# Transposing finished sums with VectorE squares and DMA, in place of TensorE transposes

### What does this kernel compute?

```python
for e in range(E):                                   # four experts, two with a weight that is not zero
    h = gelu(context_c @ ew1[e] + eb1[e])
    out = out + w_be[:, e][:, None, None] * mask[e][None, :, None] * (h @ ew2[e] + eb2[e])
x = x + out + gelu(context_c @ sw1 + sb1) @ sw2 + sb2
w = scale * weight[:, :, :, 0] * y[:, None, :]       # y: the condition of each batch
w = w * rsqrt(sum(w * w, axis=2, keepdims=True) + 1e-08)
E = x.reshape(b, in_f, img_size)                     # 256 rows of 1024
x = x + einsum('boi,bil->bol', w, E).reshape(b, img_size, out_f)
```

### What was edited?

All four groups' finished sums are now transposed by VectorE within 32x32 squares (`turn_squares`, two instructions for each group). SyncE stores the turned tile to a DRAM scratch tensor and loads it back in four pieces, so that the squares come to their places (`move_squares`). TensorE's `turn` and `turn_last` go, and so do ScalarE's copies out of PSUM; `rows` now lands in SBUF. The mixing of the second group (`conv(1)`) is placed in step 10 before block 6 instead of block 1; that of the third (`conv(2)`) behind all products of the second layer, ahead of `mix_last`, and its result is added by VectorE among the last additions. The three groups' output leaves in the turned order of columns, and the host puts it in order.

```diff
+SQ = 32
+QUARTERS = P // SQ
+TURNS = [(0, 6), (1, 7), (3, 9), (2, 10)]
+TURN_OF_PART, TURN_OF_LAST = {0: 0, 1: 1, 2: 3}, 2
+RUN = IC * HALF // QUARTERS
...
-        rows = sb("rows", [P, IC, HALF])
-        last_sums = sb("last_sums", [P, RH, IC, D])
+        rows = sb("rows", [P, QUARTERS, RUN])
+        last_sums = sb("last_sums", [P, QUARTERS, RUN])
+        turned = sb("turned", [P, QUARTERS, RUN])
...
-        BANKS_READ_AT = {0: 7, 1: 8, 2: 10}
+        BANKS_READ_AT = {0: 7, 1: 9, 2: 10}
...
-            return {0: mlp[1], 1: mlp[0], 2: mlp[0]}[k][ic]
-
-        def t_all(k, ic):
-            return t_bank(k, ic)[:, 0:PARTS[k][2] * D]
+            return {0: mlp[1], 1: mlp[1], 2: mlp[0]}[k][ic]
...
-            return (hid if r == 0 else mlp[0])[oc][:, 0:D]
+            return (hid if r == 0 else mlp[1])[oc][:, 0:D]
+
+
+        last_hi, last_lo = x_hi[:, 0], x_lo[:, 0]
+        last_sum = turned[:].rearrange("p q f -> p (q f)").rearrange("p (i n) -> p i n", i=IC)
...
-            for k, (b, r, rs, _) in enumerate(PARTS):
+
+            def move_squares(m):
+                to = last_sums if m == TURN_OF_LAST else rows
+                sp.wait_ge(squares_turned, DC * (m + 1))
+                sp.dma_start(squares[m], turned[:]).then_inc(squares_stored, 16)
+                sp.wait_ge(squares_stored, 16 * (m + 1))
+                for of in range(QUARTERS):
+                    sp.dma_start(to[:, of], squares[m, SQ * of:SQ * (of + 1)].rearrange("a at f -> at a f")).then_inc(turn_landed, 16)
+
+            def store_part(k):
+                b, r, rs, _ = PARTS[k]
                 for oc in range(DC):
                     sp.wait_ge(y_ready, DC * k + oc + 1)
-                    sp.dma_start(out[b, oc, :, r * D:(r + rs) * D],
-                                 acc[:, 2 * b + r // RH, oc, in_rows(r, rs)]).then_inc(stored, 16)
+                    sp.dma_start(out[b, oc, :, r * D:(r + rs) * D], acc[:, 2 * b + r // RH, oc]).then_inc(stored, 16)
+
+            move_squares(0)
+            store_part(0)
+            move_squares(1)
+            move_squares(2)
+            store_part(1)
+            move_squares(3)
+            store_part(2)
...
-            def copy_rows(k):
-                _, r, rs, _ = PARTS[k]
-                to = in_rows(r, rs)
+            def high_rows(k):
+                act.wait_ge(turn_landed, 16 * QUARTERS * (TURN_OF_PART[k] + 1))
                 for c in range(IC):
-                    act.wait_ge(rows_in_psum, IC * k + c + 1)
-                    nc.scalar.activation(rows_hi[:, c, to], t_all(k, c), ACT.Copy).then_inc(rows_hi_ready, 1)
-                for c in range(IC):
-                    act.wait_ge(rows_ready, IC * k + c + 1)
-                    nc.scalar.activation(rows[:, c, to], t_all(k, c), ACT.Copy).then_inc(rows_copied, 1)
+                    nc.scalar.activation(quarters(rows_hi, c), by_quarter(rows, c), ACT.Copy).then_inc(rows_hi_ready, 1)
...
-            def keep_last_sums(_):
...
-                     (8, 5): [(copy_rows, 0)], (9, 5): [(copy_rows, 1)], (11, 1): [(keep_last_sums, 0)], (11, 5): [(copy_rows, 2)]}
+                     (8, 2): [(high_rows, 0)], (10, 3): [(high_rows, 1)], (11, 7): [(high_rows, 2)]}
...
+            def turn_squares(m, c):
+                grp, t = TURNS[m]
+                dve.wait_ge(acc_ready, DC * t + c + 1)
+                if m > 0:
+                    dve.wait_ge(squares_stored, 16 * m)
+                v.transpose(turned[:].rearrange("p m (i r c b) -> p c r i m b", i=IC, r=RH, c=DC)[:, c],
+                            acc[:, grp, c].rearrange("p (r i m a) -> p r i m a", r=RH, i=IC, m=QUARTERS)).then_inc(squares_turned, 1)
+
             def low_rows(k):
-                _, r, rs, _ = PARTS[k]
                 for c in range(IC):
                     dve.wait_ge(rows_hi_ready, IC * k + c + 1)
-                    v.tensor_tensor(rows_lo[:, c, in_rows(r, rs)], t_all(k, c), rows_hi[:, c, in_rows(r, rs)],
+                    v.tensor_tensor(quarters(rows_lo, c), by_quarter(rows, c), quarters(rows_hi, c),
                                     ALU.subtract).then_inc(rows_ready, 1)

             def add_rows(k):
                 b, r, rs, _ = PARTS[k]
-                at = in_rows(r, rs)
                 dve.wait_ge(norm_ready, 1)
-                dve.wait_ge(rows_copied, IC * (k + 1))
                 for c in range(DC):
                     dve.wait_ge(conv_ready, DC * k + c + 1)
-                    v.scalar_tensor_tensor(out=acc[:, 2 * b + r // RH, c, at], in0=t_bank(k, c)[:, 0:rs * D],
-                                           scalar=norm[:, b * DC + c:b * DC + c + 1], in1=rows[:, c, at],
+                    v.scalar_tensor_tensor(out=quarters(acc[:, 2 * b + r // RH], c),
+                                           in0=t_bank(k, c)[:].rearrange("p (q f) -> p q f", q=QUARTERS),
+                                           scalar=norm[:, b * DC + c:b * DC + c + 1], in1=by_quarter(rows, c),
                                            op0=ALU.mult, op1=ALU.add).then_inc(y_ready, 1)
...
-                     (8, 5): [(low_rows, 0)], (9, 0): [(add_rows, 0)], (9, 5): [(low_rows, 1)], (10, 0): [(add_rows, 1)],
-                     (11, 5): [(low_rows, 2)], (11, 7): [(add_rows, 2)]}
+                     (7, 4): [(turn_squares, 0, 0), (turn_squares, 0, 1)], (8, 5): [(low_rows, 0)], (9, 0): [(add_rows, 0)],
+                     (9, 1): [(turn_squares, 1, 0)], (9, 4): [(turn_squares, 1, 1)], (10, 4): [(low_rows, 1)],
+                     (10, 5): [(turn_squares, 2, 0)], (10, 6): [(turn_squares, 2, 1)], (10, 7): [(add_rows, 1)],
+                     (11, 2): [(turn_squares, 3, 0)], (11, 3): [(turn_squares, 3, 1)]}
...
-            dve.wait_ge(y_ready, DC * len(PARTS))
+            low_rows(2)
+            dve.wait_ge(turn_landed, 16 * QUARTERS * len(TURNS))
             for r in range(RH):
                 dve.wait_ge(last_rows_ready[r], 1)
                 for c in range(IC):
-                    dve.wait_ge(last_sums_ready, IC * r + c + 1)
-                    v.tensor_tensor(rows[:, c, last_cols(r)], last_rows(r, c), last_sums[:, r, c],
+                    sums = last_sums[:].rearrange("p q (i r c b) -> p i r q c b", i=IC, r=RH, c=DC)[:, c, r]
+                    v.tensor_tensor(last_sum[:, c, last_cols(r)].rearrange("p (c q b) -> p q c b", c=DC, q=QUARTERS),
+                                    last_rows(r, c).rearrange("p (c q b) -> p q c b", c=DC, q=QUARTERS), sums,
                                     ALU.add).then_inc(last_rows_added, 1)
                 for c in range(IC):
                     dve.wait_ge(last_rows_added, IC * r + c + 1)
                     dve.wait_ge(last_hi_ready, IC * r + c + 1)
-                    v.tensor_tensor(rows_lo[:, c, last_cols(r)], rows[:, c, last_cols(r)], rows_hi[:, c, last_cols(r)],
+                    v.tensor_tensor(last_lo[:, c, last_cols(r)], last_sum[:, c, last_cols(r)], last_hi[:, c, last_cols(r)],
                                     ALU.subtract).then_inc(last_lo_ready, 1)
+            add_rows(2)
...
-            def turn(k):
...
-            def turn_last(_):
...
-                    pe.wait_ge(last_sums_ready, IC * (r + 1))
+                    if r == 0:
+                        pe.wait_ge(y_ready, DC * 2)
+                    else:
+                        pe.wait_ge(gelu_ready, HC * T_LAST)
...
             def conv(k):
-                b, r, rs, _ = PARTS[k]
+                b, _, _, _ = PARTS[k]
                 pe.wait_ge(mod_ready, 1 + B)
-                pe.wait_ge(rows_copied, IC * (k + 1))
-                for i in range(IC):
-                    pe.wait_ge(rows_ready, IC * k + i + 1)
-                    for o in range(DC):
-                        os = slice(o * P, (o + 1) * P)
-                        last = product(t_bank(k, o)[:, 0:rs * D], mod_hi[:, b, i, os], mod_lo[:, b, i, os],
-                                       rows_hi[:, i, in_rows(r, rs)], rows_lo[:, i, in_rows(r, rs)], i == 0, i == IC - 1)
-                        if i == IC - 1:
-                            last.then_inc(conv_ready, 1)
-
-
-            bank_read = {2: (logits_ready, 1), 3: (coef_ready, 1), 9: (y_ready, DC), 10: (y_ready, 2 * DC)}
+                pe.wait_ge(acc_ready, DC * (BANKS_READ_AT[k] + 1))
+                for o in range(DC):
+                    os = slice(o * P, (o + 1) * P)
+                    for i in range(IC):
+                        pe.wait_ge(rows_ready, IC * k + i + 1)
+                        last = product(t_bank(k, o)[:], mod_hi[:, b, i, os], mod_lo[:, b, i, os],
+                                       rows_hi[:, i], rows_lo[:, i], i == 0, i == IC - 1)
+                    last.then_inc(conv_ready, 1)
+
+
+            bank_read = {2: (logits_ready, 1), 3: (coef_ready, 1), 9: (y_ready, DC)}

             after = {(2, 2): [(logits, 0)], (3, 1): [(spread_coef, 0)],
-                     (8, 6): [(turn, 0)], (9, 1): [(conv, 0)], (9, 6): [(turn, 1)], (10, 1): [(conv, 1)],
```

(73 more changed lines are left out.)

### Where does the old version spend its time?

One profiled execution on the slowest core, in us unless ns is written; L12 is line 12 of the kernel. 1 busy time (PEld: TensorE's weight loads), 2 busy tenths in 40 slices (PEclk: granted clock), 3 DMA queues, 4 the chain that ended last, 5 costly groups with the idle time before them and its releaser, 6 DMA issues.

```text
span 275.4 us, 3870 instructions
## 1 busy us (share of the span) xinstructions
PE 270.1 (98%) x1324; PEld 230.6 (84%) x1324; DVE 180.4 (66%) x381; ACT 118.6 (43%) x221; POOL 21.8 (8%) x63
## 2 busy tenths in 40 slices
PE   7899999999999999999999999999999999999995
PEld 7688888788788888888888888889999888888895
DVE  3695879463698389857468656459888655337374
ACT  3754242222555555353534422256625232475831
POOL 2400000258700000000100000000000000000000
PEclk9999999999999999999999999999999999999999
DMA  6940000004413402240000340000020020000022
GB/s 177 381 171 2 0 1 0 2 0 136 172 14 140 155 0 56 102 155 0 2 2 14 142 155 2 4 2 2 2 79 2 0 79 2 2 0 4 4 76 76
DMA packets 5503, 15.97 MB, mean 58 GB/s; under 512 B 1248, under 2 KB 2016, under 8 KB 4448
## 3 DMA queue, kind: packets, MB, share of 16 engines
q1 hardware_dynamic: 5184, 15.26, 15.6%
q10 hardware_dynamic: 288, 0.26, 0.3%
HBM read 13.42 MB, written 2.10 MB: 56 GB/s over the span
## 4 chain that ended last, share of the span: by engine, by line
PE 95%; DMA 2%; DVE 1%; SPq 0%; ACT 0%; issue 0%; DVEq 0%
PE mlp L750 16%; PE hid L750 16%; PE mlp L752 16%; PE mlp L751 16%; PE hid L751 15%; PE hid L752 15%; DMA w_raw<-in_w1s_dram 2%; PE mlp L786 1%; SPq L270 0%; DVE w_lo L645 0%; ACT w_hi L426 0%; DVE acc L739 0%; PE mlp L797 0%; DVE rows_lo L735 0%; PE hid L797 0%
## 5 line engine op out<-in xcount | busy, mean ns | idle before, releaser
L506 ACT ACTIVATE gelu<-hid,b 128x512 f32<-128x512 f32 x64 | 44.0, 689 | 90.1 <-PE hid L752 90.1
L714 DVE CAST h_hi<-gelu 128x512 fp32r<-128x512 f32 x88 | 37.5, 426 | 64.2 <-ACT gelu L506 63.8
L750 PE MATMUL hid<-x_hi,w_hi 128*128 128x512 f32 (+1 forms) x190 | 72.5, 382 | 0.8 <-DVE w_lo L645 0.8
L751 PE MATMUL hid<-x_lo,w_hi 128*128 128x512 f32 (+1 forms) x190 | 71.9, 378 | 0.0
L752 PE MATMUL hid<-x_hi,w_lo 128*128 128x512 f32 (+1 forms) x190 | 71.8, 378 | 0.0
L752 PE MATMUL mlp<-h_hi,w_lo 128*128 128x512 f32 (+1 forms) x176 | 66.3, 377 | 0.0
L750 PE MATMUL mlp<-h_hi,w_hi 128*128 128x512 f32 (+1 forms) x176 | 66.3, 377 | 0.0
L751 PE MATMUL mlp<-h_lo,w_hi 128*128 128x512 f32 (+1 forms) x176 | 66.3, 377 | 0.0
L716 DVE TENSOR_TENSOR h_lo<-gelu,h_hi 128x512 fp32r<-128x512 f32 x88 | 61.6, 700 | 3.0
L750 PEld LDWEIGHTS hid<-x_hi,w_hi 128*128 128x128 f32 x190 | 35.7, 188 | 7.5 <-DVE w_lo L645 1.2
L752 PEld LDWEIGHTS hid<-x_hi,w_lo 128*128 128x128 f32 x190 | 35.7, 188 | 6.2
(11 more groups left out here) (141 smaller groups left out, 203.8 us busy)
## 6 DMA issues: line engine op xcount, KB each, us to landing
w_raw<-in_w1e_dram SPq DMA_DIRECT2D x4, 1024.0 KB, 4.8
w_raw<-in_w2e_dram SPq DMA_DIRECT2D x4, 1024.0 KB, 4.9
acc<-in_xt_dram SPq DMA_DIRECT2D x3, 512.0 KB, 8.4
out_dram<-acc SPq DMA_DIRECT2D x6, 256.0 KB, 2.1
w_raw<-in_w1s_dram SPq DMA_DIRECT2D x3, 256.0 KB, 6.3
w_raw<-in_w2s_dram SPq DMA_DIRECT2D x1, 768.0 KB, 7.9
acc<-in_xt_dram SPq DMA_DIRECT2D x2, 256.0 KB, 3.3
out_dram<-acc SPq DMA_DIRECT2D x3, 128.0 KB, 2.0
```

Source lines behind the costliest of these rows:

```text
L506: nc.scalar.activation(gelu[:, n % G_RING], hid_bank(n)[:], ACT.Gelu_apprx_tanh, bias=by).then_inc(gelu_ready, 1)
L714: v.tensor_copy(h_hi[:, n % H_RING], gelu[:, n % G_RING]).then_inc(h_hi_ready, 1)
L750: nc.tensor.matmul(to, s_hi, m_hi, start=first, stop=False)
L751: nc.tensor.matmul(to, s_hi, m_lo, start=False, stop=False)
```

### How fast was the old version?

| | before |
|---|---|
| median of 3 runs | 276.24 us |
| profiled execution, its own time | 277.21 us |
| profiled execution, span | 275.4 us |
| TensorE matmul busy | 270.1 us (98%) |
| VectorE busy | 180.4 us (66%) |
| ScalarE busy | 118.6 us (43%) |
| granted TensorE clock | 1.0 of full speed |
| HBM read, written | 13.42 MB, 2.10 MB |

### What was expected?

The prediction took TensorE as the bound where the change acts: 276.24 - 4.1 (transposes removed) - 0.4 (wait covered by the moved mixing) = 271.7 us. It predicted 271.8 us, range 270.9 to 273.4.

### Faster or slower?

New time over old: 0.9899, so faster.

| | before | after |
|---|---|---|
| median of 5 runs | 276.49 us (276.07 to 276.97) | 273.72 us (273.6 to 274.54) |
| profiled execution, its own time | 277.21 us | 273.65 us |
| profiled execution, span | 275.4 us | 271.9 us |
| TensorE matmul busy | 270.1 us | 266.6 us |
| HBM read, written | 13.42, 2.10 MB | 15.52, 4.19 MB |

The changed kernel is faster: ratio 0.9899, 95% interval 0.9883 to 0.9916, that is 2.8 us. The forecast was 271.8 us, range 270.9 to 273.4; the measured time lies 0.3 us above that range.

A forecast was written before the change was run, and what follows sets the result against it.

The forecast's parts named there:

- What bounds the kernel: Where the change acts, TensorE is the bound: busy all 10.00 us from 200 to 210 us, VectorE 8.71.
- The price of the transposes: On TensorE, each group of eight transposes holds the chain for 1.02 us; removing four groups saves 4.1 us.
- VectorE's transposes: Eight new VectorE transposes, estimated at 0.7 to 1 us each, fall into steps where VectorE has idle time.
- the case in which VectorE falls behind: Scattered writes cost several times the estimate; TensorE waits 6 us or more in steps 9 to 11: about 278 us.
- The store and loads have several blocks of time to land: The turned groups' way through DRAM lands in time; the forecast's sum has no cost for it.
- The mixing moved later, 0.4 us less: At the end, the third group's 12 products, some 2.8 us, cover TensorE's wait for the last sums: about 0.4 us less.
- A few tenths: At the end, VectorE's two added 0.7 us operations and the third group's stores may give back a few tenths of a us.

### Why was the prediction too low, and what the change did?

**The main cause.** The change was forecast to save 4.5 us and saved 2.8 (ratio 0.9899, 0.9883 to 0.9916). It took 3.5 us off TensorE, and gave 0.77 us back at the end, where 0.4 us more were to be saved, because the loads that put the third group's squares in place run at a mean busy share of only 0.24 to 0.26 over the 16 DMA engines (some 90 GB/s), and the last of them lands 6.5 us after its issue. With the same bytes in the same pieces, but each load cut so that 32 partitions are outermost instead of 4 pieces, the share was 0.90, the loads landed in 2.4 to 3.8 us, and the kernel took 272.53 us (ratio to before 0.9853, 0.9836 to 0.9869), 1.2 us below the change as it was. The rest of the miss, 0.6 us, is that the removed transposes were priced too high. (A hidden block is TensorE's work on 128 hidden columns; the starts of these blocks are the fixed points by which the traces are compared.)

- **What bounds the kernel (right).** The forecast had TensorE as the bound where the change acts. It is busy there but for a pause of 0.1 us and a wait of 0.4 us near the end. Up to the last hidden block the blocks after start earlier by what the removed transposes had taken (and five of them by 2.8 us more for a while, since the mixing of the second group, which stood ahead of them, now comes behind), and TensorE waits for none of VectorE's new work.
- **The price of the transposes (mechanism right, size off).** The forecast took 1.02 us for each group of eight from the chain of waits, 4.1 us for four. They gave 3.49 us: 0.79 us for each of the first two groups, 0.9 and 1.0 for the others, read from the starts of the hidden blocks around them. With every transpose of the kernel before issued twice, the block behind the last group came 3.50 us later, 0.87 us for each group. The 1.02 us was of one group, the dearest, and for that one it came out; but TensorE also paused 0.12 us there, which the other three did not have. That is 0.6 us of the miss.
- **VectorE's transposes (right).** They took 0.70 us each for 128x512 elements, at the lower edge of the estimate of 0.7 to 1 us. (The estimate went by the engine's other operations of that size; in the kernel before they run from 0.43 us for a cast to 0.75.) The feared slowing by scattered writes did not come, and neither did the case in which VectorE falls behind and the kernel takes 278 us.
- **"The store and loads have several blocks of time to land" (the step that failed).** The forecast put the way through DRAM at nothing and never added it up for the third group, whose mixing comes last. VectorE finishes turning that group at 250.1 us; its store takes 2.6 us, the three issues ahead of the last load 1.7 us, and the last load 6.5 us: 260.96 us. The mixing was due at 262.1 us, with the first part of the splitting by ScalarE and VectorE (0.64 and 0.56 us in the chain) and the way from engine to engine still to come. TensorE lost 0.46 us there, VectorE's last operations came later, and with them the last stores.
- **The mixing moved later, 0.4 us less (right as a mechanism, lost to the loads).** The third group's mixing, put ahead of the last one, was to cover a wait of TensorE for the last sums, which cost 0.40 us before. With the loads cut the other way the stretch from the last hidden block to the end takes 15.79 us, against 16.16 us before: 0.37 us less, and no wait of TensorE in it. With the loads as the change had them it takes 16.93 us. So the forecast of 0.4 us less came out as 0.77 us more, 1.2 us of the miss, and the 1.14 us between 16.93 and 15.79 are the price of the late landing.
- **"A few tenths" given back at the end (there, but not for the reason given).** The forecast feared that VectorE's two added operations and the third group's stores would crowd the end; its sum does not hold this. VectorE's last addition did come 0.24 us later behind TensorE's last product, and the end 0.49 us later behind the issue of the last store. But with the loads cut the other way, and the same operations and stores in place, these two pieces take 0.82 and 2.29 us, where the kernel before has 0.84 and 2.25: what was given back is a consequence of the late landing. With the third group's store left out the end came 2.51 us after the last issue instead of 2.74, so some 0.2 us goes to these stores as long as the landing is late; its time, 0.9898 of before where the change has 0.9899, does not decide, and the rest is not shown.

The two sums: forecast 4.1 + 0.4 = 4.5 us; measured 3.49 - 0.77 = 2.7 us in the traces, 2.8 by the medians.

### What carries over to other kernels?

Work taken off a saturated engine pays what the next instruction starts earlier, not the busy time or the row of a chain that runs to a modelled end: read it from the starts on either side, and for each group, since the dearest of four (1.0 us) does not stand for the others (0.79 to 0.9). When a transfer takes over such work, add up its way (store, issues, landing) for the group with the least time to spare, and look which dimension stands outermost in both of its patterns: a DMA share that stays at a quarter while a load is late is a reason to cut the load another way; here that raised the share to 0.90 and saved 1.2 us.

### What did the runs show of the hardware that was not expected?

- Four loads of 128 KB each in pieces of 1 KB ran at about 90 GB/s at a DMA share of 0.24 to 0.26 with 4 outermost, and at 235 GB/s at a share of 0.90 (mean of a 2 us window) with 32 outermost. An issue of the first form took 508 ns on SyncE's queue at the median, of the second 432 ns.
- VectorE's transpose in 32x32 squares of 128x512 float elements, scattered into four dimensions, took 702 ns, as much as a plain subtraction of that size (686 ns).
- A row of eight TensorE transposes shows 1.04 us, and the next product starts 0.79 us after the row's start; doubled, sixteen show 1.91 us and take 1.67 (190.97 to 192.64).
